# Joining the inverse's blocks with square tiles on TensorE

### What is the reference?

```python
q, k, v = silu(conv4(x @ W_qkv))           # per head, 128 channels
Tm = -(k_beta @ k.T) * decay               # strictly lower part
inv = solve_triangular(eye - Tm, eye, lower=True, unit_diagonal=True)
u = inv @ v_beta
w = inv @ (k_beta * exp(gc))
# then per chunk: v_new = u - w @ S0; out = q * exp(gc) @ S0 + attn @ v_new
# S1 = S0 * exp(g_last) + k_dec.T @ v_new
core = gated_rmsnorm(out, z) @ W_out
x = x + layernorm(core)
x = x + layernorm(ternary_ffn(layernorm(x)))
```

### What does the change do?

The level-0 products `LM.0` and `MY.0` now treat a pair of groups in one step: two 32x32 products per unit, one with its output at partitions 0 to 31 and one at 64 to 95. `MY.0` was one product per unit over 128 rows against a `Y` with zeros in the unused blocks, and is now two products over 32 rows each, so `Y0` and the memset for its zeros go. Level 1 puts even units' output at partitions 0 to 63 and odd units' at 64 to 127, and `X` is kept in the half of the unit's side; the padding of `X` and `Y1` with zeros goes as well. The `lift` copies and the `YX` transposes are cut in two, one per side. The evictions of `Y` cover 96 or 128 partitions instead of 32 or 64. The orders of all engines but SyncE change.

```diff
...
+        proj.K.6 proj.K.7 kT.0 kU.0 gram.0.0 proj.Q.0 proj.Q.1 kU.1 kT.1 gram.0.1 gram.1.0 gram.1.1 kU.2
+        proj.Q.2 kT.2 kT.3 kU.3 gram.2.0 gram.2.1 gram.3.0 gram.3.1 proj.Q.3 eg.0 eg.1 proj.Q.4 proj.Q.5 eg.2
+        proj.Q.6 proj.Q.7 proj.V.0 proj.V.1 proj.V.2 proj.V.3 proj.V.4 proj.V.5 qT.0 qT.1 proj.V.6 proj.V.7
+        proj.Z.0 proj.Z.1 proj.Z.2 proj.Z.3 LM.0.0 LM.0.1 MY.0.0 MY.0.1 kq.0 qT.2 kq.1 vT.0.0 vT.0.1 kq.2 LM.1.0
+        LM.1.1 LM.1.2 vT.1.0 MY.1.0 MY.1.1 LM.1.3 vT.1.1 MY.1.2 MY.1.3 ye.0 kq.3 ye.1 vT.2.0 vT.2.1 qT.3 st.0
+        st.1 total kS.0 eg.3 kS.1 ye.2 yo.0 yo.1 vT.3.0 vT.3.1 o.0 o.1 ye.3 st.2 st.3 kS.2 kS.3 oT.0 oT.1 yo.2
+        yo.3 o.2 o.3 out.0 oT.2 out.1 oT.3 out.2 out.3""",
...
-        pack.3.3 blocks sub.0.62 flip.1 flip.0 proj.V.0 proj.V.1 proj.V.2 YX.0.0 kq.0 kq.1 YX.0.1 proj.V.3
-        proj.V.4 proj.V.5 kq.2 YX.0.2 YX.0.3 proj.V.6 proj.V.7 ye.0 ye.1 kq.3 total kS.0 kS.1 ss.Q.0 ye.2 ss.Q.1
-        below.0 digits.0 fac.0 ye.3 fac.1 ss.Q.2 o.0 o.1 kS.2 kS.3 below.1 digits.1 fac.2 o.2 ss.Q.3 fac.3 o.3
+        pack.3.3 blocks sub.0.62 flip.1 proj.V.0 flip.0 proj.V.1 ss.Q.0 proj.V.2 proj.V.3 YX.0.0 kq.0 YX.0.1
+        kq.1 kq.2 YX.0.2 YX.0.3 proj.V.4 proj.V.5 proj.V.6 proj.V.7 ye.0 ss.Q.1 ye.1 kq.3 kS.0 ss.Q.2 ss.Q.3
+        kS.1 total below.0 ye.2 digits.0 fac.0 fac.1 ye.3 o.0 o.1 kS.2 kS.3 below.1 digits.1 fac.2 o.2 fac.3 o.3
...
-        Y = [sb("Y0", [P, 2, UG, P // 2]), sb("Y1", [P, 2, UG, P // 2])]
+        Y0, Y1 = sb("Y0", [P, NG // 2, 2 * UG, BLK]), sb("Y1", [P, NG, HG, P // 2])
...
+        def lift(b, side):
+
+            at, to = slice(BLK * b, BLK * b + BLK), P // 2 * side + BLK * b
+            x_b = X[to:to + BLK].rearrange("p g (h i) c -> p (g h) i c", i=2)
+            return x_b[:, :, side, at], xm[at, 0].rearrange("p (m i) c -> p m i c", i=2)[:, :, side, :]
...
-                elif name == "pad":
-
-                    pool.memset(X[P // 2:], 0.0).then_inc(padded, 1)
-                    pool.memset(Y[1][P // 2:], 0.0).then_inc(padded, 1)
                 elif name == "preset":
                     pool.wait_ge(xn_ready, 1)
-                    pool.memset(Y[0][:], 0.0).then_inc(y_preset, 1)
-                    pool.memset(X[0:BLK, :, :, BLK:], 0.0).then_inc(y_preset, 1)
+                    pool.memset(X[0:BLK, :, :, BLK:], 0.0).then_inc(x_preset, 1)
+                    pool.memset(X[P // 2:P // 2 + BLK, :, :, BLK:], 0.0).then_inc(x_preset, 1)
...
-                x_g, m_g, y_g, l_g = X[:, g], M[:, g], Y[lv][:, g % 2], Lneg[:, g]
                 low, high = slice(0, P // 2), slice(P // 2, P)
-                if name == "LM" and lv == 0:
-
-                    pe.wait_ge(flipped, 1)
-
-                    right = g % 2
-                    at = slice(2 * BLK * right + BLK, 2 * BLK * right + 2 * BLK)
-                    col = 2 * BLK * right
-                    units = Lneg[:, g - right:g - right + 2].rearrange("p g u t -> p (g u) t")
-                    each(step, lambda i: [(units[at, i, col:col + BLK], xm[at, 1, UG * (g - right) + i, :])], BLK,
-                         2 * UG)
-                elif name == "LM":
+                if lv == 0:
+
+                    pair_units = Lneg[:, 2 * g:2 * g + 2].rearrange("p g u t -> p (g u) t")
+                    if name == "LM":
+                        pe.wait_ge(flipped, 1)
+                    else:
+                        pe.wait_ge(y_made[0], ORDINAL["LM", 0, g])
+                        pe.wait_ge(flipped, 2)
+                    ps = bank(step)
+                    for i in range(2 * UG):
+                        u = 2 * UG * g + i
+                        for right in range(2):
+                            to = slice(2 * BLK * right, 2 * BLK * right + BLK)
+                            dst = ps[to, i * BLK:(i + 1) * BLK]
+                            if name == "LM":
+                                at = slice(2 * BLK * right + BLK, 2 * BLK * (right + 1))
+                                ins = pe.matmul(dst, pair_units[at, i, to], xm[at, 1, u, :], start=True, stop=True)
+                            else:
+                                ins = pe.matmul(dst, xm[to, 0, u, :], Y0[to, g, i, :], start=True, stop=True)
+                    ins.then_inc(work_filled, 1)
+                    return
+                if name == "LM":
 
                     pe.wait_ge(m_cleared, 1)
-                    pe.wait_ge(m_made[0], g + 1)
+                    pe.wait_ge(m_made[0], ORDINAL["MY", 0, g // 2])
                     pe.wait_ge(placed[2], 1)
                     pe.wait_ge(placed[3], 1)
-                    each(step, lambda u: [(l_g[:, u, low], m_g[:, u, high])], P // 2, UG)
-                elif name == "MY" and lv == 0:
-
-                    pe.wait_ge(y_made[0], g - g % 2 + 2)
-                    pe.wait_ge(flipped, 2)
-                    each(step, lambda u: [(xm[:, 0, UG * g + u, :], y_g[:, u, :])], P // 2, UG)
-                elif name == "MY":
-
-                    pe.wait_ge(padded, 2)
-                    pe.wait_ge(y_made[1], g + 1)
+                else:
+
+                    pe.wait_ge(x_preset, 2)
+                    pe.wait_ge(y_made[1], ORDINAL["LM", 1, g])
                     pe.wait_ge(x_made[0], g + 1)
-                    pe.wait_ge(lifted[0], 1)
-                    pe.wait_ge(lifted[1], 1)
-                    each(step, lambda u: [(x_g[:, u, :], y_g[:, u, :])], P // 2, UG)
+                    pe.wait_ge(lifted[0], 2)
+                    pe.wait_ge(lifted[1], 2)
+                ps = bank(step)
+                for u in range(UG):
+                    side = half_of(u % 2)
+                    dst = ps[side, u // 2 * (P // 2):(u // 2 + 1) * (P // 2)]
+                    if name == "LM":
+                        ins = pe.matmul(dst, Lneg[high, g, u, low], M[high, g, u, high], start=True, stop=True)
+                    else:
+                        ins = pe.matmul(dst, X[side, g, u, :], Y1[side, g, u // 2, :], start=True, stop=True)
+                ins.then_inc(work_filled, 1)
...
-                    act.wait_ge(y_preset, 1)
-                    col = BLK * (g % 2)
-                    dst = Y[0][2 * col:2 * col + BLK].rearrange("p a u c -> p (a u) c")[:, :, col:col + BLK]
-                    act.activation(dst, filled(step).rearrange("p a b -> p (a b)")[0:BLK]
-                                   .rearrange("p (u c) -> p u c", c=BLK), ACT.Copy).then_inc(y_made[0], 1)
+                    act.activation(Y0[0:3 * BLK, g].rearrange("p u c -> p (u c)"), flat(step)[0:3 * BLK],
+                                   ACT.Copy).then_inc(y_made[0], 1)
                 elif name == "LM":
 
-                    act.activation(Y[1][0:P // 2, g % 2], by_unit(step)[0:P // 2], ACT.Copy).then_inc(y_made[1], 1)
+                    act.activation(Y1[:, g].rearrange("p m c -> p (m c)"), flat(step)[:, 0:HG * P // 2],
+                                   ACT.Copy).then_inc(y_made[1], 1)
                 elif name == "MY" and step[1] == 0:
 
-                    ps = by_unit(step)
-                    act.activation(M[0:BLK, g, :, BLK:2 * BLK], ps[0:BLK, :, 0:BLK], ACT.Copy)
-                    act.activation(M[2 * BLK:3 * BLK, g, :, 3 * BLK:], ps[0:BLK, :, BLK:],
+                    ps = flat(step).rearrange("p (u c) -> p u c", c=BLK)
+                    m_pair = M[:, 2 * g:2 * g + 2].rearrange("p g u t -> p (g u) t")
+                    act.activation(m_pair[0:BLK, :, BLK:2 * BLK], ps[0:BLK], ACT.Copy)
+                    act.activation(m_pair[2 * BLK:3 * BLK, :, 3 * BLK:], ps[2 * BLK:3 * BLK],
                                    ACT.Copy).then_inc(m_made[0], 1)
                 elif name == "MY":
 
-                    act.activation(M[0:P // 2, g, :, P // 2:], by_unit(step)[0:P // 2], ACT.Copy).then_inc(m_made[1], 1)
+                    ps = flat(step)[:, 0:HG * P // 2].rearrange("p (m c) -> p m c", c=P // 2)
+                    m_g = M[0:P // 2, g].rearrange("p (m i) t -> p m i t", i=2)
+                    act.activation(m_g[:, :, 0, P // 2:], ps[half_of(0)], ACT.Copy)
+                    act.activation(m_g[:, :, 1, P // 2:], ps[half_of(1)], ACT.Copy).then_inc(m_made[1], 1)
...
-                    dve.wait_ge(m_made[0], g + 1)
-                    dve.transpose(X[BLK:2 * BLK, g, :, 0:BLK], M[0:BLK, g, :, BLK:2 * BLK]).then_inc(x_made[0], 1)
+                    dve.wait_ge(m_made[0], ORDINAL["MY", 0, g // 2])
+                    for side in range(2):
+                        to = P // 2 * side + BLK
+                        x_g = X[to:to + BLK, g].rearrange("p (m i) c -> p m i c", i=2)[:, :, side, 0:BLK]
+                        m_g = M[0:BLK, g].rearrange("p (m i) t -> p m i t", i=2)[:, :, side, BLK:2 * BLK]
+                        ins = dve.transpose(x_g, m_g)
+                    ins.then_inc(x_made[0], 1)
```

More of the change, by code:

```diff
@@ L37 @@
     "tensor": """
[L38 to L42, removed]
@@ L43 @@
```

(69 more changed lines are left out.)

### What does the profiler show before the change?

The page is one execution under the profiler, slowest core; times in us unless marked ns, Lnnn a source line. Parts: engine busy times, 40 slices in busy tenths (PEclk is TensorE's granted clock), DMA queues, the critical chain, the costliest instruction groups (busy, mean ns, idle before and its releaser), DMA issues.

```text
span 151.9 us, 3290 instructions; the slowest of 8 cores (150.7 to 151.9 us)
## 1 busy us (share of the span) xinstructions
PE 138.2 (91%) x1092; PEld 121.7 (80%) x1092; DVE 123.4 (81%) x321; ACT 114.8 (76%) x342; POOL 73.6 (48%) x119
## 2 busy tenths in 40 slices
PE   7889998897999999999579999999989999998980
PEld 7779785696898888843179999999989999887970
DVE  0637998899889899999999799998389795797653
ACT  3133899999885569999899999899968755514661
POOL 7733999869986999999940650610030000000000
PEclk9999999999999999999965999999999999999999
DMA  5780842643104445451039850000044000000000
GB/s 112 247 290 12 263 154 70 211 140 94 44 4 138 145 152 167 134 170 69 0 88 321 227 201 0 4 0 0 0 142 140 0 6 0 0 0 0 4 0 35
DMA packets 3888, 14.38 MB, mean 95 GB/s; under 512 B 416, under 2 KB 928, under 8 KB 3488
## 3 DMA queue, kind: packets, MB, share of 16 engines
q1 hardware_dynamic: 3872, 14.17, 29.9%
HBM read 14.04 MB, written 0.13 MB: 93 GB/s over the span
## 4 chain that ended last, share of the span: by engine, by line
PE 52%; DVE 29%; ACT 10%; issue 4%; DMA 2%; DVEq 0%; ACTq 0%
PE work L615 12%; PE pair L615 11%; DVE pair L1124 7%; DVE prod L1120 7%; PE proj L615 6%; PE proj L793 5%; PE proj L581 4%; DVE Lneg L1250 3%; PE work L633 3%; DMA x_sb<-in_x 2%; PE work L822 2%; ACT chan_k L875 2%; PE work L688 2%; ACT Lneg L970 2%; DVE chan_k L349 2%
## 5 line engine op out<-in xcount | busy, mean ns | idle before, releaser
L581 PE MATMUL proj<-yo,w_raw 128*128 128x256 f32 (+1 forms) x192 | 37.8, 347 | 1.5 <-DVE chan_k L349 1.4
L581 PEld LDWEIGHTS proj<-yo,w_raw 128*128 128x128 f32 x192 | 31.4, 190 | 6.1 <-DVE chan_k L349 2.4
L349 DVE SCALAR_TENSOR_TENSOR chan_v<-raw_v,small,chan_v 128x255 f32<-128x255 f32 (+2 forms) x48 | 20.4, 495 | 0.1
L349 DVE SCALAR_TENSOR_TENSOR chan_k<-proj,small,chan_k 128x255 f32<-128x255 f32 (+2 forms) x48 | 19.0, 472 | 1.2 <-ACT chan_k L875 1.1
L444 POOL TENSOR_TENSOR chan_q<-chan_q,shifted 128x256 f32<-128x256 f32 x24 | 17.5, 728 | 1.9
L467 POOL TENSOR_TENSOR chan_q<-chan_q,eg 128x512 f32<-128x512 f32 x4 | 5.6, 1394 | 26.0 <-PE pair L633 12.6
L439 POOL TENSOR_TENSOR shifted<-raw_q,small 128x256 f32<-128x256 f32 x24 | 14.7, 613 | 0.0
L1124 DVE TENSOR_TENSOR pair<-prod,pair 128x31 f32<-128x31 f32 (+15 forms) x31 | 10.7, 346 | 1.1
L1120 DVE TENSOR_TENSOR prod<-lb,pair 128x31 f32<-128x31 f32 (+15 forms) x31 | 10.5, 338 | 1.1
L875 ACT ACTIVATE chan_k<-proj,small 128x256 f32<-128x256 f32 x16 | 6.6, 474 | 3.6 <-PE proj L581 3.6
L581 PE MATMUL proj<-w_raw,yo 128*128 128x512 f32 x16 | 7.6, 605 | 1.2 <-ACT zs L1020 1.1
(11 more groups left out here) (283 smaller groups left out, 391.7 us busy)
## 6 DMA issues: line engine op xcount, KB each, us to landing
w_raw<-in_w_pieces SPq DMA_DIRECT2D x16, 512.0 KB, 4.1
ffn_raw<-in_w_ffn SPq DMA_DIRECT2D x3, 1024.0 KB, 11.2
w_o<-in_w_out SPq DMA_DIRECT2D x4, 512.0 KB, 5.2
x_sb<-in_x SPq DMA_DIRECT2D x1, 256.0 KB, 3.5
small<-in_small SPq DMA_DIRECT2D x1, 144.5 KB, 3.3
out<-x_sb SPq DMA_DIRECT2D x1, 128.0 KB, 2.0
```

What stands on the lines that cost most here:

```text
L349: engine.scalar_tensor_tensor(out=acc, in0=src, scalar=w_conv[:, s, h, TAPS - 1 - back:TAPS - back], in1=acc, op0=ALU.mult, op1=ALU.add).t ...
L581: ins = pe.matmul(ps, a, b, start=(i == 0), stop=(i == len(terms) - 1))
```

### What were the times without the change?

| | before |
|---|---|
| time, median of 3 | 153.57 us (153.56 to 154.71) |
| profiled execution, slowest core | 151.9 us span |
| PE busy | 138.2 us (91%) |
| VectorE busy | 123.4 us (81%) |
| ScalarE busy | 114.8 us (76%) |
| GpSimd busy | 73.6 us (48%) |
| chain that ended last | PE 52%, DVE 29%, ACT 10%, issue 4%, DMA 2% |

### Did it help?

The kernel now needs 1.5% more time.

| | before | after |
|---|---|---|
| time, median | 153.56 us | 156.28 us |
| ratio to before | | 1.0149 (95% interval 1.0113 to 1.0186) |
| profiled execution, slowest core | 151.9 us span | 154.6 us span |

The kernel became 1.5% slower; 152.3 us was predicted, with 154.3 as the upper end.

The account below looks back on a forecast made before the run. The prediction took VectorE to set the pace where the change acts. Its terms, 0.8 + 0.9 + 0.6 - 0.5, counted at two thirds, took about 1.2 us off 153.57, giving 152.3 us, range 150.3 to 154.3.

Parts of the forecast that it names:

- VectorE, not TensorE, sets the pace: From 93 to 100 us all three engines are full, so a TensorE saving counts only if VectorE ends earlier too.
- neighbouring 32x32 products on different quarters might overlap and halve the joins: In TensorE's four join steps, overlap would remove up to half of roughly 16 us, some 4 to 8 us.
- 0.8 us was to be had: At the first `ye`, TensorE takes it up at 105.41 where 104.60 would have been possible, so 0.8 us to gain.
- the work after 105 us was taken to be the same: After 105 us, the same work in slightly another order; no term of the sum for it.
- terms for VectorE: VectorE's gaps closing, 0.9 us before the second `kq` and 0.6 in the gram stage, against 0.5 added by block transposes.
- The wait of 0.86 us before the second product of q and k: VectorE's gap before the second `kq`, counted as 0.9 us saved in the sum.
- The gaps of 0.6 us in the gram stage: VectorE's gaps of 0.33 and 0.27 us in the gram stage, counted as 0.6 us saved.
- The halved transposes: On VectorE, block transposes double in number at half width, one of 0.44 us becoming two of about 0.28; 0.5 us added.
- The strongest way to the other side: A 1.27 us VectorE pass before the third `ye` and later gram products make TensorE wait, giving about 155 us.
- slower by over 1%: Outcome for the whole kernel, given chance 0.10, beside 0.42 for faster by over 1% and 0.48 for within 1%.

### Why was the prediction wrong?

The main cause of the loss: the change made TensorE's joins short, TensorE ran out of work ahead of the first `ye` (the step of VectorE that the recurrence waits for), stood idle for 1.4 to 3.0 us, and on some cores its clock fell to half 0.7 to 1.1 us after the recurrence, which is bound by TensorE, had begun. Three of eight cores of the profile had it; they needed 48.5 to 48.7 us from the first `ye` to the end, the other five 46.9. The slowest core is the time. Fourteen products whose result nobody reads, put in the idle time, took the kernel from 156.28 to 154.41 us. With the new tiles in the orders of the kernel before, the idle time lay elsewhere but cost about the same: 155.13 us, and 153.25 with twenty such products in it.

The second cause is VectorE, which reaches the first `ye` 1.7 us later in the mean (105.31 against 103.63). The stretch behind it, 0.8 us shorter at full clock, gives back half. That leaves the 0.5% by which the kernel with the fourteen products is still behind (154.41 us); with GpSimd's steps put back in their old order as well it took 153.47 us, and the loss was gone.

Point by point:

- That VectorE, not TensorE, sets the pace up to the first `ye` was right. TensorE's busy share from 93 to 100 us fell from 7.00 to 5.41 of 7 us, and no core started `ye` earlier.
- That neighbouring 32x32 products on different quarters might overlap and halve the joins was right: 128 instructions in 2.21 us against 64 in 2.11. The Trainium skill, "TensorE: Matmul & The Clock Gate", section "Part 3: Packing small matmuls — row/col tiling", says that products at different tile positions run at the same time; the trace agrees, with 17 ns each instead of 33.
- The step that failed first: 0.8 us was to be had because TensorE would be ready when the first `ye` is, and the work after 105 us was taken to be the same. TensorE was ready, at 103.9 us, but its idle time was booked as free, and the clock of the stretch behind it as unchanged. On a core that kept its clock the new order did gain here: 46.9 us from `ye` to the end, where before it was 47.3 to 48.1, so about 0.8 us. On a core that lost it, 1.6 to 1.8 us went the other way. The trace of before had shown the price already: its second products of level 0 ran 32 in 3.62 us at a clock of 0.50, after two waits of 1 us (the row is below), and 16 in 1.08 us at 1.00, so 113 against 67 ns. The Trainium skill's page "TensorE: Matmul & The Clock Gate", section "What's actually happening", has the idle array at 1.2 GHz and the busy one at 2.4; the trace agrees, with 0.50 against 1.00 in its rows and 113 against 67 ns.

```profile
79.39 3.62 PE L615 MATMUL pair<-Y,xm 128*32 128x64 f32 x32 [0.97 <-ACT Y L1035]
```

- Of the terms for VectorE, one came true, one had the wrong sign, one was too small and one was missing. The wait of 0.86 us before the second product of q and k was to close, and did. The gaps of 0.6 us in the gram stage, where the products of k with k are made, were to close too. Instead the block transpose starts 0.63 us later in the mean (48.74 against 48.11), because GpSimd starts the bulk of the copies that it reads at 44.15 us on core 0 (43.21 on core 5), before at 41.13, and VectorE waits 0.80 us for the last. With GpSimd's old order alone it starts at 47.90 us.
- The halved transposes were to add 0.5 us. Eight of them take 2.51 us, four whole ones took 1.63, so 0.88 us. And what the prediction didn't have at all: VectorE's convolution steps of V took 21.9 us in all, before 20.4; the longest of them run beside GpSimd's copies (the last section has them). From the first transpose behind the block inversion to `ye` it is 31.0 us on every core, before 29.5 to 30.3.
- The joins themselves ran at half clock for longer (0.50, 0.50 and 0.72 in the three stretches from 80 to 92 us on core 0; before, on core 5, 0.50, 0.97 and 1.00), and that cost nothing: VectorE waits for nothing from the end of the inversion to `ye`.
- The strongest way to the other side that was named, a 1.27 us VectorE pass ahead of the third `ye`, did not come: at full clock the stretch after `ye` is shorter than before. The way that happened was the clock, and it was not on the list, so that slower by over 1% got a chance of 0.10.

The sum, for the slowest core against that of before (154.6 against 151.9 us): block inversion ends 0.9 us later (0.6 in the mean of the cores), from there to `ye` it is 1.1 us longer, and from `ye` to the end it is 48.7 instead of 48.0 us. The last term is two that oppose each other: 1.1 us gained by the new order of that stretch (48.0 to the 46.9 of the cores at full clock), 1.8 lost to the clock (46.9 to 48.7). Taking away the idle time and GpSimd's new order together gave 153.47 us, even with the kernel before: that TensorE is busy for 4.7 us less (133.5 against 138.2) bought nothing.

### What carries over to other kernels?

A saving on an engine that is not the one that sets the pace becomes idle time, and here 2 to 3 us of it on TensorE was not free, as the next stage was bound by that engine: look at the clock by core and by stretch, not at the mean (two cores with means of 0.956 and 0.955 were 2.8 us apart). Where the spans of the cores spread after a change, split each at a common event; the groups show where the time lies. Fill the gap with products that end before the wait does, or with real work (not tried here), and then judge the change.

### What did the runs show of the hardware that was not expected?

- Which core loses its clock where differs within one execution of one program: cores 0, 1 and 6 had it at half from about 107 us, cores 2, 5 and 7 lost it between 96 and 104 us, where it cost nothing (0.76, 0.69 and 0.64 from 96 to 100), and cores 3 and 4 kept 1.00 from 92 us on. The length of the wait alone doesn't decide it: core 3 waited 2.99 us and kept 1.00, core 6 waited 2.02 and didn't. In each of the three executions at 155.54 to 156.30 us the slowest core was at 153.8 to 154.6 us and others at 151.8. By these spans at least one of the eight was hit each time, though the clock by stretch is on record for one of them alone.
- Products of 64x64 that read the same rows 64 to 127 and write different halves of the partitions overlap too: 32 in 1.10 us, where 32 products as wide that read all 128 rows took 2.08.
- Two products that read different rows and write one PSUM bank at different partitions overlapped: 128 in 2.21 us, 17 ns each.
- Two of VectorE's convolution steps took 1250 and 1262 ns instead of 470 while GpSimd's two copies of 32x1024 ran; in the kernel before the longest on the same core took 1120. The times of VectorE's steps on core 5 (count, then least, median and greatest ns), and GpSimd's timeline there:

```profile
L359 DVE SCALAR_TENSOR_TENSOR chan_v<-raw_v,small,chan_v x7: 468/470/1262, 93.7 to 97.7; 128x255 f32<-128x255 f32 x3, 128x254 f32<-128x254 f32 x2, 128x253 f32<-128x253 f32 x2
```

```profile
93.67 2.21 POOL L553 COPY M<-xm 32x1024 f32<-32x1024 f32 x2
```

The Trainium skill, "SBUF — State Buffer", section "SBUF: two separate sides", states that VectorE and GpSimd share one pair of ports, held for a whole instruction, and that VectorE needs it for operations with two SBUF inputs; a step that is 780 ns longer, beside a copy of about 1.1 us, agrees.
